# TensorE's loop over six layers of a local attention pipeline written out

### What does this kernel compute?

```python
qkv = x @ Wqkv
q, k, v = jnp.split(qkv, 3, -1)                      # 16 heads of 64
q = l2norm(q) * qs
k = l2norm(k) * ksc
q = q * cos * scale + rotate_half(q) * sin * scale
k = k * cos * inv + rotate_half(k) * sin * inv
# windows of 32 queries see their own 32 keys and the 32 before them
sim = jnp.einsum('bhwie,bhwje->bhwij', bq, bk2) * QK_SCALE
sim = jnp.where(mask, -jnp.finfo(sim.dtype).max, sim)
attn = jax.nn.softmax(sim, -1)
out = jnp.einsum('bhwij,bhwje->bhwie', attn, bv2)
x = out.reshape(b, n, INNER) @ Wo
...
hg = xn @ W1 + b1                                    # xn: layer norm of x
a, gate = jnp.split(hg, 2, -1)
a * jax.nn.gelu(gate, approximate=False) @ W2 + b2
```

### Which lines change?

TensorE's loop over layers runs when the program is built, and no longer on the device. `l` is then an ordinary integer, so every number that a wait of TensorE compares with in the pipeline is a constant. TensorE's program holds the 192 steps one after another in place of 32 steps with a jump back. The matmuls, their order and the waits are the same. ScalarE, VectorE, GpSimd and SyncE keep their loops over layers.

```diff
             pe.wait_ge(act_took, TOOK_FIRST["act"] + PER_GROUP["act"])
             pe.wait_ge(dve_took, TOOK_FIRST["dve"] + PER_GROUP["dve"])
             pe.wait_ge(out_loaded, 16)
-            with pe.Fori(0, LAYERS) as l:
+            for l in range(LAYERS):
                 for u in range(NCH):
                     g = NCH * l + u
                     layer_ahead = l + (u + 1) // NCH
```

### Where does the old version spend its time?

How to read it: one execution, slowest core, us unless ns; L and a number is a source line. 1 busy time by engine, 2 the same in 40 slices (tenths; PEclk the granted TensorE clock), 3 DMA queues, 4 the chain that set the end, 5 groups by cost and what they waited for, 6 DMA issues and landing times. The chain is left out here.

```text
span 7068.4 us, 207422 instructions
## 1 busy us (share of the span) xinstructions
PE 6643.9 (94%) x80134; PEld 3787.2 (54%) x80134; DVE 4894.7 (69%) x10360; ACT 3504.0 (50%) x6403; POOL 3197.1 (45%) x1555
## 2 busy tenths in 40 slices
PE   7998999989989989999979999999999999999998
PEld 3444444444444444444346666666666666666665
DVE  5676666666643335555478888888888888888886
ACT  3454445445533323444445555555555555555554
POOL 1101100110110001111168878888888887887885
PEclk9999999999989988999989999999999999999999
DMA  0000000000000000000022222222222222222222
GB/s 35 4 1 1 4 1 1 4 1 1 1 25 0 0 9 1 1 1 1 1 62 47 49 66 52 46 69 50 49 63 55 47 63 56 48 47 72 47 48 59
DMA packets 334642, 209.90 MB, mean 30 GB/s; under 512 B 240520, under 2 KB 268848, under 8 KB 333248
## 3 DMA queue, kind: packets, MB, share of 16 engines
q1 hardware_dynamic: 333632, 196.17, 11.5%
HBM read 39.70 MB, written 2.10 MB: 6 GB/s over the span
## 5 line engine op out<-in xcount | busy, mean ns | idle before, releaser
L1624 POOL TENSOR_TENSOR D_roped<-D_by_cos,D_by_sin 128x1024 f32<-128x1024 f32 x388 | 917.0, 2364 | 561.4 <-DVE D_by_sin L1944 511.5
L1626 POOL TENSOR_TENSOR D_rnorm<-D_norm_c,const_minus_half 128x16 f32<-128x16 f32 x388 | 1129.5, 2911 | 28.9 <-DVE D_norm_c L1955 17.3
L488 DVE TENSOR_REDUCE A_att_part_max<-A_psum 128x1 f32<-128x512 f32 x1024 | 660.9, 686 | 191.1 <-PE A_psum L372 190.7
L1630 POOL TENSOR_TENSOR D_roped<-D_roped,D_rnorm 128x1024 f32<-128x1024 f32 x388 | 738.0, 1902 | 55.7
L478 POOL TENSOR_TENSOR A_att_inverse_wide<-A_att_inverse,A_att_one 128x512 f32<-128x512 f32 x64 | 66.5, 1039 | 1528.4 <-DVE A_att_inverse L499 1528.4
L381 PEld LDWEIGHTS A_psum<-const_ident,A_att_probs 128*128 128x128 f32 x4096 | 442.0, 142 | 429.1 <-issue 258.4
L1949 DVE TENSOR_REDUCE D_norm<-D_square 128x8 f32<-128x512 f32 x776 | 510.9, 678 | 169.8 <-ACT D_square L1879 161.6
L446 ACT ACTIVATE A_att_probs<-A_psum,A_att_neg_max 128x1024 f32<-128x1024 f32 x512 | 565.6, 1109 | 93.2 <-DVE A_att_neg_max L493 93.2
L381 PE MATMUL A_psum<-const_ident,A_att_probs 128*128 128x128 f32 x4096 | 569.8, 281 | 34.7 <-DVE A_att_probs_t L432 21.0
L449 ACT ACTIVATE A_att_probs_t<-A_psum 128x512 f32<-128x512 f32 x512 | 304.7, 595 | 578.8 <-PE A_psum L381 578.8
L372 PE MATMUL A_psum<-A_k_all,A_q_all 64*128 64x512 f32 x2048 | 526.1, 633 | 46.6 <-ACT A_att_probs L446 41.1
(11 more groups left out here) (260 smaller groups left out, 13265.0 us busy)
## 6 DMA issues: line engine op xcount, KB each, us to landing
D_values<-D_values SPq DMA_DIRECT2D x1544, 64.0 KB
D_k_t<-D_k_t SPq DMA_DIRECT2D x386, 64.0 KB
D_x_chunk<-D_xb SPq DMA_DIRECT2D x98, 128.0 KB, 2.7
D_x_tile<-D_xa SPq DMA_DIRECT2D x390, 32.0 KB, 1.9
D_table<-local_rotary SPq DMA_DIRECT2D x14, 640.0 KB, 6.8
B_w<-gated_w SPq DMA_DIRECT2D x2, 2048.0 KB, 10.4
D_q_w<-local_qkv SPq DMA_DIRECT2D x7, 512.0 KB, 3.5
D_k_w<-local_qkv SPq DMA_DIRECT2D x7, 512.0 KB, 5.6
```

The lines of the kernel that those rows point to most:

```text
L488: dve.tensor_reduce(self.part_max[:, h, c:c + 1], self.scores[h][:, c * CH:(c + 1) * CH], AX.X, ALU.max).then_inc(self.part_maxed, 1)
L1624: pool.tensor_tensor(roped[:, which, :], by_cos[:, which, :], by_sin[:, which, :], ALU.add).then_inc(cos_sin_added, 1)
L1626: pool.tensor_tensor(rnorm[:, which, :], norm2_c[:, which, :], consts["minus_half"][:, 0:H], ALU.pow).then_inc(rnorm_made, 1)
L1630: pool.tensor_tensor(heads, heads, rnorm[:, which, :].unsqueeze(2).to_broadcast([P, H, DH]), ALU.mult).then_inc(qk_normed, 1)
```

### How fast was the old version?

| | |
|---|---|
| median of 3 runs | 7078.9 us (7074.16 to 7082.85) |
| the profiled execution: time | 7070.15 us |
| the profiled execution: span | 7068.4 us |
| mean granted TensorE clock | 0.972 |
| PE busy | 6643.9 us (94%), 80134 matmuls |
| DVE busy | 4894.7 us (69%) |
| ACT busy | 3504.0 us (50%) |
| POOL busy | 3197.1 us (45%) |
| pipeline of the local stack in the span | about 3700 to 6990 us |

### Faster or slower?

Run time stayed within half a per cent, up by 0.49%.

| | median, us | lowest to highest, us | ratio to before (95%) |
|---|---|---|---|
| before | 7078.53 (7 runs) | 7074.16 to 7082.85 | |
| layers written out | 7113.4 (7 runs) | 7097.36 to 7120.7 | 1.0049 (1.0038 to 1.0059) |

The kernel became 0.49% slower, 35 us. One of the seven runs after took 17130.17 us; the highest above is that of the other six, and the ratio leaves it out.

The account below looks back on a forecast made before the run. The prediction took TensorE to bound the local stack, busy 536.39 of 550 us. Gains of 15 us before the masks and 7 us at jumps, less 4 us, sum to 18 us off 7078.9: 7061 us, range 7030 to 7084 us.

Parts of the forecast that it names:

- TensorE bounds the stage, and only its idle time can be won: Local stack: TensorE busy 536.39 of 550 us, so only its idle 2.5%, some 80 us over the pipeline, can be won.
- Three quarters of the gaps before the masks go, 15 us: Before the masks: constant waits remove three quarters of 20.4 us of "issue" gaps, 47 averaging 0.43 us, about 15 us.
- Five jumps at 1.4 us, 7 us: Before the scores, behind the loop's jumps back: five gaps at 1.4 us vanish, a gain of 7 us.
- The other 18 gaps before the scores stay as they are: Before the scores, in straight code: the other 18 gaps, of about 1.25 us, stay unchanged.
- ScalarE and the DMA take back 4 us: TensorE arriving earlier waits more for ScalarE's square (16.1 us) and the values' DMA (6.7 us), losing 4 us.
- The way to the other side that I named: Straight code fetched worse: 18 gaps before the scores double, 23 us, plus 15 us of waits, about 7099 us; slower 0.09.

### Why was the prediction wrong?

**The main cause of the loss.** With constants to compare with, TensorE's next block of 256 instructions is, in most steps where a block ends late in the burst of scores, fetched some 3 us later, only when the burst has begun. The burst, 256 instructions in 1.48 us, outruns the fetch. In the changed kernel the packet came 0.4 us after the burst's start and TensorE stood for 1.88 us; in the kernel before, in a step of the same kind with 20.5 pairs left in place of 27, it came 3.3 us before and TensorE did not stand. Over the pipeline the gaps in the scores went from 30.3 us (24) to 81.5 us (47). With TensorE's code straight but its waits still on registers the kernel took 7058.75 us, 0.27% less than before, with 27.2 us (17) of these gaps; the changed kernel, straight code with constants, took 7113.4 us. In 65 steps of the changed kernel and 66 of that one the boundary lay in the last 43 of the 128 pairs, and 47 steps against 17 had a gap. By the ratios to the kernel before, 0.9973 and 1.0049, the two are 54 us apart. That the gaps also differ by 54 us is in part chance: the changed kernel waits less before the masks, so TensorE's idle time in the pipeline differs by 27.5 us (87.0 and 114.5), and the pipelines of the profiled executions by 41 us. With satisfied waits put in so that a block always ended in the same places, some 32 and 2 pairs before the end of the burst, registers in place of constants took the kernel from 7243.07 to 7135.1 us and the 48 gaps at 32 pairs to none.

**TensorE bounds the stage, and only its idle time can be won: held.** Its matmuls were the same 80134. In the eight profiled executions of this study the pipeline took longer where TensorE was idle longer: from 3372.5 us with 87 us idle, over six kernels in the same order, to 3437.9 us with 147 us idle; the two that kept nearly 100 of the gaps had 209 and 226 us idle and took 3534 and 3531 us.

**Three quarters of the gaps before the masks go, 15 us: the effect held, the reading of it did not.** All 20.4 us of "issue" there went. But I took 47 gaps of 0.43 us on average for register work. Over the whole pipeline they were 43 small ones of about 0.2 us, and five of 2.1 to 2.6 us, 11.7 us in all, at the five jumps back. With straight code and register waits they came to 10.4 us in 51.

**Five jumps at 1.4 us, 7 us: the term was mis-sized, and its row misread.** The gap of 1.39 us that I put just behind the first jump belongs to a step five later. The jump's own gaps, before the masks and 55 pairs into the first scores, sum to 17 us over five jumps. Straight code with registers won 19 us in all by the ratio 0.9973.

**The other 18 gaps before the scores stay as they are: this is the step that failed.** They were put at no change; the gaps there grew by 51 us, from 24 to 47. I saw that gaps before the scores are TensorE without instructions, and then treated them as a fixed part of straight code. They depend on where in the burst a block ends and on how early its successor is fetched, and the constants changed the second. In the changed kernel every step has a gap whose boundary lies 0.5 to 37 pairs before the end of the scores, apart from the steps just behind the feed-forward's long products (one in 16 of those with a boundary in the last 43 pairs). In the kernel before, the places at 20.5, 27 and 43 pairs never had one, those at 29.5 in 3 cases of 12, those at 7 and less nearly always.

**ScalarE and the DMA take back 4 us: did not happen.** Those waits shrank, from 25.0 to 16.6 us over the pipeline. That a TensorE held up in the scores meets its partners ready is my reading; with straight code and registers, which had few gaps, they were 26.7 us.

**The way to the other side that I named was right in kind.** I priced a doubling of the gaps at 23 us, on the ground that straight code is fetched worse than a loop, and gave the slower side 0.09. The doubling came (24 to 47 gaps, 51 us), for another reason: straight code with registers did not have it. I had the row that mattered and priced it as an afterthought; a gap without any wait, in the densest burst of the program, deserved the question what sets it before any sum.

**What stays open.** Why the fetch comes earlier with registers was not shown. As far as the runs tell, it is the register work outside the five waits at the masks that does it: with the boundaries put in fixed places and registers only at the masks, the kernel took 7238.0 us and kept the 48 gaps, with registers everywhere else 7109.75 us and lost them. It is not a matter of the boundary's place, which was the same to within two pairs; the satisfied waits that filled the steps were fewer where the registers were more (101 and 55 in four steps), and no run separates the two there. Three gaps of 4.3 to 5.2 us in the changed kernel lie exactly 169 blocks apart, which is two layers; such a one is in the straight kernel with registers too (5.2 us), and none in the loop. They fall in the step, once in a layer, in which the next layer's weights for queries and keys are loaded. The stretch of 2 us just before the late packet of the first of them, which began at 4712.32 us (the last three numbers are TensorE's granted clock, the DMA engines' busy share and GB/s):

```profile
4710.00:4712.00 2.00, 0.00 (x0) 0.00 (x0) 0.00 (x0) 0.00 (x0) 2.00 (x2) 1.00 1.03 412
```

The DMA engines are busy all through, 1.03 by this count, and at 0.92 to 1.04 in such stretches before the other three, where they average 0.23 over the pipeline. That the packet waits behind the weights' traffic is likely from this, and no run moved the loads to show it.

### What carries over to other kernels?

Where the trace shows idle time on TensorE that ends in the middle of a run of matmuls with no wait, count the instructions: if the places are 256 apart or a multiple of it, the engine outruns its instruction fetch. No other engine and no data are late there, and making them faster is no cure. Dense bursts of small matmuls are where this bites, and any edit that moves instructions (99 satisfied waits ahead of this pipeline were worth 165 us) or lightens the sequencer's work around them can cost more than it saves. Take the parts of such an edit apart: here the straight code was worth 19 us, and the cheaper waits, the part that looked like a gain without risk, lost 54.

### What did the runs show of the hardware?

- A burst of 128 pairs of weight load and matmul (64 x 32 weights, 64 columns, float32) goes through in 1.48 us, 5.8 ns an instruction. That is faster than blocks arrive when a packet is asked for at the burst's start: from the packet's start to TensorE's next matmul were 2.1 to 3.0 us in all 336 gaps in the scores, of eight traces.
- The block grid does not start anew at the target of a jump: in the kernel before, the gaps lie at the same places of the program, by their number modulo 256 (46 or 47), in all six turns, the first of which is entered without a jump. The jump itself costs 2.1 to 2.6 us before the masks and 0.5 to 1.5 us more in the scores.
- The Trainium skill, in "Runtime: NRT & Kernel Launch", section "Instruction fetch mechanics", says that a taken branch out of the current window is an instruction-fetch stall and that kernels therefore prefer full unrolling. The jumps agree, with 17 us over five, and so does the straight code that kept its registers, at 0.9973. The whole change does not: unrolled with constants it was slower, 1.0049.
- The same section says that the fetch is hidden because the sequencer issues an instruction more slowly than blocks are filled. In the bursts of scores here it is not hidden: 81.5 us of gaps in the kernel after.
